# Softmax denominators, look-ahead statistics and the residual's bias placed elsewhere in a gated cross-attention block

### What does this kernel compute?

```python
q = _qdq(layernorm(x)) @ _qdq(wq).T + bq
k, v = jnp.split(cond @ wkv.T + bkv, 2, axis=-1)
attn = softmax(einsum('bnhd,bmhd->bhnm', q, k) / sqrt(32))
o = einsum('bhnm,bmhd->bnhd', attn, v)
x = x + tanh(g_xattn) * (_qdq(o) @ _qdq(wp).T + bp)
h = layernorm(x)
fuse = silu((h @ gate_w) * gate_scale) * ((h @ up_w) * up_scale)
x = x + tanh(g_ffn) * ((fuse @ down_w) * down_scale)
```

### What does the change do?

Three things are edited. (1) Units with tile 3 of groups 1 and 2 are no longer added by VectorE; TensorE reduces them with `sums`, as it does tile 7. (2) The first four steps of `x_ahead` for x two batches on, `bn_stats` of one tile each, leave the DOWN stage; they are made in units 1, 2, 3 and 4 of the next attention stage and the aggregate, which was in unit 3, in unit 5. (3) GpSimd no longer waits for the denominators (`den_out`) before it adds the bias to the residual in batches 1 to 3, and so does it as soon as the residual has been loaded.

```diff
--- before.py
+++ after.py
@@ -114,9 +114,7 @@
 D_BANK.update({n: FREE_RING[k % 4] for k, n in enumerate(WIDE)})
 D_BANK_LAST = {n: k % 8 for k, n in enumerate(D_SEQ_LAST)}
 
-
-AHEAD_UNITS = ((3, 5, 7, 18, 20) + tuple(range(22, 30)), (3,) + tuple(range(8, 25)))
-AHEAD_EARLY = (2, 2)
+AHEAD_UNITS = ((3, 5, 7, 18, 20) + tuple(range(22, 30)), tuple(range(1, 6)) + tuple(range(8, 25)))
 STREAM0 = [s for n in A_SEQ0 for part in STEPS0.get(n, []) for s in part] + LEAD0 + UNIT_LIST0
 assert [s for s in STREAM0 if s[0] == "D"] == DIFFS
 STREAM0 = [s for s in STREAM0 if s[0] in "RSW"]
@@ -137,7 +135,7 @@
 P_RING = (2, 3)
 
 
-ADDED = (tuple(range(MT - 1)),) * G
+ADDED = ((0, 1, 2, 3, 4, 5, 6), (0, 1, 2, 4, 5, 6), (0, 1, 2, 4, 5, 6), (0, 1, 2, 3, 4, 5, 6))
 ADD_HEADS = 2
 ADD_PARTS = HG // ADD_HEADS
 ADD_UNITS = [g * MT + t for g in range(G) for t in ADDED[g][1:]]
@@ -662,7 +660,6 @@
                 else:
                     if b < B - 1:
                         inverse_deviation(variance_of_x(b + 1))
-                    pool.wait_ge(den_out, b + 1)
                     residual_bias(b)
                 inverse_deviation(variance_of_x2(b))
                 ahead = b + 2 < B
@@ -1137,8 +1134,7 @@
             for b in range(B):
                 last = b == B - 1
 
-                if b == 0:
-                    ahead = x_ahead(1)
+                ahead = x_ahead(b + 1) if not last else None
                 for u in range(UNITS):
                     g, t = divmod(u, MT)
                     if b == 0:
@@ -1241,14 +1237,9 @@
                     beside(name)
                 if b == 0:
                     dve.wait_ge(w_done, W_STEPS)
-                ahead = x_ahead(b + 2) if b + 2 < B else None
                 for t in range(NT):
                     name = f"DOWN{t}"
-                    for part in AHEAD.get(name, []) if not last else []:
-                        if part == [("S", G - 1, 0)] and ahead:
-                            for _ in range(AHEAD_EARLY[0]):
-                                next(ahead)
-                        maxima(b + 1, part)
+                    beside(name)
                     dve.wait_ge(d_full, d_full_count(b, name))
                     if t >= 2:
                         dve.wait_ge(x_done, b * NT + t - 1)
@@ -1256,8 +1247,6 @@
                                             ALU.mult).then_inc(d_free, 1)
                     dve.wait_ge(d_free, d_free_count(b, name))
                     nc.vector.tensor_tensor(xres[:, t, :], xres[:, t, :], down[:, t % 2, :], ALU.add).then_inc(x_done, 1)
-                for _ in range(AHEAD_EARLY[1] if ahead else 0):
-                    next(ahead)
 
 
         @block.tensor
```

### What does the profiler show before the change?

The page is one execution under the profiler, slowest core; times in us unless marked ns, Lnnn a source line. Parts: engine busy times, 40 slices in busy tenths (PEclk is TensorE's granted clock), DMA queues, the critical chain, the costliest instruction groups (busy, mean ns, idle before and its releaser), DMA issues.

```text
span 941.9 us, 13509 instructions
## 1 busy us (share of the span) xinstructions
PE 862.4 (92%) x4952; PEld 310.3 (33%) x4952; DVE 676.2 (72%) x1304; ACT 554.0 (59%) x693; POOL 250.2 (27%) x236
## 2 busy tenths in 40 slices
PE   5987888999899999899899999999899999974998
PEld 2421121124433332234443332234433332222443
DVE  6787968938676779968676779968676768785222
ACT  5546777661556559872556559872556559862330
POOL 1145789770027600010017600010012200020130
PEclk9998999999999999999999999999999999995899
DMA  9334244410201133200111143200100023200001
GB/s 334 92 85 132 80 125 116 126 46 0 48 26 46 44 125 90 52 1 1 41 34 46 43 121 96 51 1 1 40 12 1 18 79 96 52 1 0 1 1 45
DMA packets 37106, 55.28 MB, mean 59 GB/s; under 512 B 8944, under 2 KB 15152, under 8 KB 37040
## 3 DMA queue, kind: packets, MB, share of 16 engines
q1 hardware_dynamic: 35120, 48.13, 17.9%
q0 software_dynamic: 1920, 6.29, 2.2%
HBM read 31.21 MB, written 4.19 MB: 38 GB/s over the span
## 4 chain that ended last, share of the span: by engine, by line
PE 64%; DVE 17%; ACT 9%; issue 9%; DMA 1%; POOL 0%; ACTq 0%; DVEq 0%
PE ps L1285 33%; PE ps L1612 9%; PE ps L1427 7%; PE ps L1444 6%; DVE acc L1044 5%; ACT r L800 5%; PE ps L1406 4%; PE ps L1458 1%; PE ps L1466 1%; DVE am L899 1%; PE ps L1269 1%; DVE r L1177 1%; DVE r L1019 1%; ACT r L825 1%; ACT r L708 1%
## 5 line engine op out<-in xcount | busy, mean ns | idle before, releaser
L800 ACT ACTIVATE r<-ps 128x1024 f32<-128x1024 f32 x256 | 251.1, 1022 | 67.5 <-PE ps L1427 65.1
L1427 PE MATMUL ps<-qst,kst 97*128 97x512 f16 x512 | 139.6, 385 | 14.2 <-ACT r L800 12.7
L1019 DVE CUSTOM_DVE_ANT_0 kst<-ps,kst 128x512 f32<-128x512 f32 x192 | 124.6, 686 | 34.4 <-PE ps L1406 32.7
L1444 PE MATMUL ps<-r,vv 128*32 128x512 f32 x1024 | 137.3, 608 | 3.4 <-ACT r L800 3.2
L1044 DVE TENSOR_TENSOR acc<-acc,r 128x1024 f32<-128x1024 f32 x120 | 138.8, 1219 | 0.0
L759 ACT ACTIVATE kst<-ps 128x1024 f32<-128x1024 f32 x96 | 98.1, 1022 | 56.5 <-PE ps L1341 56.1
L675 POOL TENSOR_TENSOR r<-xq,r 128x512 f16<-128x512 f32 x48 | 57.3, 1193 | 145.4 <-ACT r L850 145.0
L1285 PE MATMUL ps<-xs,w_gate 128*128 128x512 f16 x384 | 92.2, 384 | 1.5 <-DVE xs L1209 1.5
L1285 PE MATMUL ps<-xs,w_up 128*128 128x512 f16 x384 | 91.1, 380 | 0.0
L1612 PE MATMUL ps<-w_down,r 128*128 128x512 f16 x384 | 88.7, 380 | 0.0
L1427 PEld LDWEIGHTS ps<-qst,kst 97*128 97x128 f16 x512 | 37.3, 98 | 153.8 <-ACT r L800 109.5
(11 more groups left out here) (148 smaller groups left out, 1284.9 us busy)
## 6 DMA issues: line engine op xcount, KB each, us to landing
kst<-k_reg SPq DMA_DIRECT2D x192, 64.0 KB
qst<-q_reg SPq DMA_DIRECT2D x192, 32.0 KB
xs<-in_x SPq DMA_DIRECT2D x4, 1024.0 KB, 5.9
cf<-in_ctxT POOLq DMA_DIRECT2D x16, 256.0 KB, 3.5
xres<-in_x SPq DMA_DIRECT2D x4, 1024.0 KB, 5.2
out<-xres SPq DMA_DIRECT2D x16, 256.0 KB, 2.0
acc<-in_down_w SPq DMA_DIRECT2D x10, 256.0 KB, 2.6
vv<-in_wkvT SPq DMA_DIRECT2D x2, 1024.0 KB, 9.8
```

The lines of the kernel that those rows point to most:

```text
L800: nc.scalar.activation(prob[:, s:s + 2, :], ps[:, first_bank:first_bank + 2, :], ACT.Exp, scale=SCALE).then_inc(exp_done, 1)
L1019: ins = nc.vector.tensor_tensor_reduce(kept(b, n)[:, k, :], bank(PAIR + k), kept(b, n)[:, k, :], 1.0, -3.0e38, ALU.add, ALU.max, mx[:, g % ...
L1427: mm = nc.tensor.matmul(bank(first_bank + k), kst[0:97, g % 2, j + k, t * P:(t + 1) * P], qst[0:97, g % 2, j + k, :], start=True, stop=True)
L1444: mm = nc.tensor.matmul(ps[j * DH:(j + 1) * DH, O_BANK, :], vv[:, t, h * DH:(h + 1) * DH], prob[:, p_slot(b, u, j), :], start=(t == 0), st ...
```

### How fast was the old version?

| | before |
|---|---|
| median of 3 runs | 941.45 us |
| profiled execution, its own time | 943.72 us |
| its span | 941.9 us |
| granted TensorE clock, mean | 0.982 |
| TensorE busy | 862.4 us (92%) |
| VectorE busy | 676.2 us (72%) |
| ScalarE busy | 554.0 us (59%) |
| GpSimd busy | 250.2 us (27%) |
| line 1044, VectorE add of 128x1024, x120 | 138.8 us, 1219 ns each |
| line 632, GpSimd add of 128x512, x16 | 19.8 us, 1269 ns each |

### What happened to the run time?

Run time went up by 1.0%.

The changed kernel took 951.43 us (median of four runs, 951.26 to 953.22), the kernel before 942.59 us beside it (940.72 to 943.83). The ratio is 1.0102, with a 95% interval of 1.0085 to 1.0118: 1.0% or about 9.6 us slower. The profiled execution of the changed kernel has a span of 951.6 us (941.9 before), and a mean granted TensorE clock of 0.978 (0.982).

What follows compares the result with a forecast made beforehand. TensorE, with ScalarE's exponentials beside it, was taken to set the attention's pace unless VectorE's head sums came late for the totals. Sum: 2 x (1.3 - 1.0 - 0.1) + 1.7 = 2.1 us slower, 943.6 us; range 941.2 to 946.5.

Steps and rivals of the forecast that it cites:

- The failed step: Residual's four GpSimd bias adds, 4.96 us, are waited for only long after they end; starting them sooner counted as nothing.
- The other term of that step: First totals, batches 1 and 2: group 0 loses about 1.3 us by late sums; no clock loss was counted.
- The statistics moved into units 1 to 4: Group 0, batches 1 and 2: three statistics of 0.61 us push back VectorE's adds; about 1.3 us lost in each.
- The dropped head sums: Groups 1 and 2: 1.0 and 0.1 us won in batches 1 and 2, 1.7 us lost in the last batch.
- That TensorE and not the exponentials bounds a unit: Attention units, 1.96 us each: TensorE sets the pace, so one more sum costs 0.86 us in last-batch groups 1 and 2.

### Why was the prediction wrong?

I forecast 943.6 us, 2.1 us slower, in a range of 941.2 to 946.5; the kernel took 951.43 us, 9.6 us slower by the ratio. Two of the three parts were sized rightly. The third, counted as nothing, was the main cause.

In what follows a head sum is one VectorE add of probabilities into `acc` (128x1024, line 1044), the totals are TensorE's reduction of `acc` at the end of a group of 8 units, group 0 is the first group of a batch's attention, and the x steps are VectorE's work ahead on the x of the next batch, the statistics among them.

**The failed step: "adds of VectorE show 1.22 us throughout, so I count nothing for starting them sooner".** By it, starting GpSimd's four bias adds on the residual sooner was to cost nothing. The main cause of the loss is that these bias adds now run beside VectorE's head sums of group 0 in batches 1 and 2. With the wait for the denominators put back and the rest of the change kept, the kernel took 945.73 us, 3.4 us above the kernel before in place of 9.6. With nothing changed but that wait taken out it took 952.50 us, 10.8 us above. The trace shows the mechanism. A head sum (SBUF to SBUF, two inputs) starts 1.14 us after the one ahead of it, but 2.2 us when a bias add runs beside it, and four bias adds take 7.2 to 8.8 us in batches 1 and 2 in place of 4.96. So in these batches one engine stands still while the other works. Of the 3.43 us by which the first totals of batch 1 come later, 2.16 go with the bias adds (23.83 us from the last transposes to the totals, 21.67 with the wait put back) and 1.27 with the moved statistics.

The rows that I relied on could not show this. Before, the bias adds ran only when the denominators were out, beside VectorE operations that read PSUM, in the last batch also beside a reduction with one SBUF input, and no head sum ever met one. The Trainium skill, "SBUF — State Buffer", section "Who interferes with whom", says that a VectorE instruction with two SBUF inputs contends with a GpSimd instruction that reads SBUF, and that the second one is blocked for the whole instruction. The 2.2 us in place of 1.14 agree with that; the last batch, told below, does not in full.

**The other term of that step: a late sum costs more than its delay.** I added delays and took TensorE's clock as given. In the changed kernel TensorE is idle for 3.4 us before the first totals of batches 1 and 2. After it the granted clock is 0.50, 1.2 GHz, and in batch 1 scores and values take 1.82 and 1.87 us in place of 0.97 and 0.99. With zero matmuls in that idle time the clock stayed at 1.00 and the kernel took 948.22 us against 951.43, so the clock is some 2 to 3 us of the loss (4.5 us by the traces of the profiled executions). The statistics alone left TensorE idle for 1.27 us before the totals of batch 1, and the clock stayed at 1.00. The Trainium skill, "TensorE: Matmul & The Clock Gate", Part 1, has an idle TensorE fall back to 1.2 GHz, and these windows agree.

The traces add up. From the last transposes before batch 1's attention to those before batch 3's it is 424.64 us in the kernel before, 434.10 in the changed kernel (9.5 more), 425.23 with the wait put back (0.6 more) and 429.63 with the wait out and the idle time filled (5.0 more). So in these two batches the missing wait costs 8.9 us: 4.5 by the half clock and 4.4 by the slowed sums, which is near the 2 x 2.16 us read above. The whole-kernel times give 6.2 us for it; a part of the difference lies in the last feed-forward block, as said at the end of this section.

**The statistics moved into units 1 to 4: right.** Forecast were 1.3 us in each of two batches, 2.6 us, as VectorE's statistics of the next x push its head sums back. With this part alone the first totals came 1.27 us later and the kernel took 944.66 us against 941.47, 2.7 us by the ratio.

**The dropped head sums: right.** Two head sums less in each of groups 1 and 2, reduced by TensorE instead, were forecast to win 1.1 us in each of batches 1 and 2 and to lose 1.7 us in batch 3, 0.5 us won in sum. With this part alone the kernel took 940.90 us against 941.47 (ratio 0.9997, no difference that can be measured), and groups 1 and 2 took 18.3 us. In the last batch of the changed kernel a middle group takes 18.30 us, where it took 17.44. That TensorE and not the exponentials bounds a unit was the condition for it, and the 0.86 us came in full.

**The parts do not add.** Alone they come to 10.8 + 2.7 - 0.3 = 13.2 us; together they cost 9.6. GpSimd reaches the bias adds only after the x steps' inverse deviation, which now waits for an aggregate two units later: it starts the bias at 361.24 us in the changed kernel and at 356.17 us, when the residual has been loaded, with the wait removed alone. So only two head sums of group 0 are hit in place of four, and the first totals come 3.4 us late in place of 4.15. The late statistics hide a part of the collision.

Left open: in the last feed-forward block the first 192 matmuls take 41.60 us in the changed kernel and 42.90 before, and the granted clock in their first 6 us is 1.00 and 0.74. The same matmuls take 41.60 us with the head sums dropped alone and 43.74 us with the wait put back. So whole-kernel times differ by up to 2.1 us in this block for a reason that no run here isolates.

### What carries over to other kernels?

Before moving an operation of GpSimd, list which operands VectorE's instructions have in the stretch it moves into. That their durations are constant in a trace says nothing about what happens when the two meet, if they never met there. An operation with slack is best kept where it was seen to do no harm, as here beside VectorE's reads of PSUM, or where VectorE is off the chain. Where TensorE waits on a chain that another engine sets, price the wait in two parts, the delay and the half clock that may follow a longer one, and look at the granted clock in the windows behind each such wait.

### What did the runs show of the hardware that was not expected?

Which engine loses is not always the same. In batches 1 and 2 sums and bias adds took turns. In the last batch of the changed kernel the first bias add fell into an unbroken run of ten head sums, and there GpSimd alone waited (timeline, VectorE and GpSimd):

```profile
784.15 11.43 DVE L1041 TENSOR_TENSOR acc<-acc,r 128x1024 f32<-128x1024 f32 x10
```

```profile
790.73 5.99 POOL L630 TENSOR_TENSOR xres<-xres,bp_bc 128x512 f32<-128x512 f32 x1 [35.21 <-DMA xres<-in_x]
```

Ten sums in 11.43 us are 1.14 each, unslowed, while one bias add took 5.99 us and ended only after the run, though four of the sums began after it. So the early bias cost nothing in that group: from the last transposes to the first totals it is 20.40 us in the last batch, as before. The other three bias adds came later, and the first two sums of the next group took 3.33 us in place of 2.36, off the chain. With the wait removed alone the next group took 17.44 us, as before. What decides between taking turns and waiting out the whole run, these runs do not show.

An instruction with one tensor input can be slowed too. In batch 1 of the changed kernel two x steps (TENSOR_SCALAR of 128x512 f32, SBUF to SBUF) ran beside the last two bias adds and took 2.90 us. With the wait removed alone the bias adds were over before the same two steps began, and they took 0.99 us:

```profile
365.93 0.99 DVE L932 TENSOR_SCALAR xs<-xs,mv,rstd 128x512 f32<-128x512 f32 x2
```

In the changed kernel these steps were off the chain.

The clock can also fall late: with the wait removed alone, the totals of batch 1 after 4.1 us of idle time still took 1.06 us, and only the scores behind them 1.82 us, where 0.97 is usual.
